# Four key copies of the preparation moved from VectorE to ScalarE, and ScalarE's order changed around them

### What does this kernel compute?

```python
q = (h @ Wq).reshape(b, s, 16, 16); k = (h @ Wk).reshape(b, s, 4, 16); v = (h @ Wv).reshape(b, s, 4, 16)   # h = layernorm(x)
q = rope(q); k = rope(k)                       # on the first 8 of 16 dimensions
x = x + softmax(q @ k.T / 4) @ v @ Wo          # all 1024 keys, 4 query heads for one key head
x = x + ffn0(layernorm(x))                     # weights made ternary by a threshold from mean(|w|)
x = x + windowed_attention(layernorm(x))       # 32 heads
x = x + ffn1(layernorm(x))                     # ternary weights, gelu
```

### What does the change do?

Tiles 4 to 7 are copied by ScalarE (`move_late_k`) and count on a semaphore `kT_late_moved`. The waits on the keys follow: the transposes of tiles 6 and 7 and slot 0 wait on the new semaphore. On ScalarE the copies and casts of tile 7 (`move_qkv(7)`, `qk_high(7)`) now stand ahead of `weight_sum(0)`, which stands between the key copies of tiles 5 and 6.

```diff
                 for o, h0, h1, ready, moved in groups[0 if u < QTILES else 2:]:
                     rows = min(P, SO - u * P) if ready is not kT_ready else P
-                    if ready is kT_ready and u > QTILES:
+                    if ready is kT_ready and u > QTILES + 2:
+                        e.wait_ge(kT_late_moved, u - 5)
+                    elif ready is kT_ready and u > QTILES:
                         e.wait_ge(moved, u - 1)
...
                 if n == 0:
-                    e.wait_ge(kT_moved, NK)
+                    e.wait_ge(kT_late_moved, NK // 2)
...
+            def move_late_k(u):
+                e.wait_ge(kT_ready, u + 1)
+                act.copy(KT[0:TW, :, u * P:(u + 1) * P],
+                         bank16(key_bank(u))[0:TW, 0:4 * P].rearrange("p (h s) -> p h s", h=4)).then_inc(kT_late_moved, 1)
...
             qk_high(6)
+            move_qkv(7)
+            move_late_k(4)
+            qk_high(7)
+            move_late_k(5)
             weight_sum(0)
-            move_qkv(7)
-            qk_high(7)
+            move_late_k(6)
+            move_late_k(7)
             for n in range(1, 4):
                 weight_sum(n)
...
             first_half_max(0)
             rope0(7)
-            move_k(4)
-            first_half_max(1)
-            move_k(5)
-            first_half_max(2)
-            move_k(6)
-            first_half_max(3)
-            move_k(7)
-            first_half_max(4)
+            for n in range(1, 5):
+                first_half_max(n)
```

More of the change, by code:

```diff
@@ L269, in build @@
         kT_moved = sem("kT_moved")
+        kT_late_moved = sem("kT_late_moved")
         half_ready = sem("half_ready")
```

### What does the profiler show before the change?

How to read it: one execution, slowest core, us unless ns; L and a number is a source line. 1 busy time by engine, 2 the same in 40 slices (tenths; PEclk the granted TensorE clock), 3 DMA queues, 4 the chain that set the end, 5 groups by cost and what they waited for, 6 DMA issues and landing times.

```text
span 188.1 us, 4521 instructions; the slowest of 8 cores (186.7 to 188.1 us)
## 1 busy us (share of the span) xinstructions
PE 175.5 (93%) x1697; PEld 105.4 (56%) x1697; DVE 151.9 (81%) x324; ACT 101.6 (54%) x234; POOL 111.5 (59%) x122
## 2 busy tenths in 40 slices
PE   7989977999999998999999999999999897999994
PEld 2447732454545544445555554765555676888772
DVE  6599879978797876579788898639999999887674
ACT  2147764579899769868484824333305322434440
POOL 6388410099999999960543629987376774613200
DMA  4829999999400000000000000221000220000001
GB/s 108 223 53 256 263 280 331 321 299 336 149 0 3 2 0 3 0 0 3 0 3 0 5 0 0 52 44 21 17 0 10 48 47 2 0 3 0 0 0 56
DMA packets 13684, 13.83 MB, mean 74 GB/s; under 512 B 5632, under 2 KB 12000, under 8 KB 13408
## 3 DMA queue, kind: packets, MB, share of 16 engines
q1 hardware_dynamic: 12960, 13.03, 24.9%
q10 hardware_dynamic: 704, 0.52, 1.1%
HBM read 12.24 MB, written 0.26 MB: 66 GB/s over the span
## 4 chain that ended last, share of the span: by engine, by line
POOL 28%; DVE 25%; PE 25%; issue 6%; ACT 1%; POOLq 0%; DVEq 0%; ACTq 0%
POOL work L1917 6%; POOL t L1915 6%; POOL t L1919 5%; PE psum L822 4%; PE psum L789 3%; PE psum L938 3%; PE psum L757 3%; DVE mneg L1520 3%; PE psum L744 2%; DVE area L1675 2%; DVE area L1673 2%; DVE mneg L1596 2%; DVE area L1653 2%; POOL area L1924 2%; PE psum L698 2%
## 5 line engine op out<-in xcount | busy, mean ns | idle before, releaser
L1304 ACT ACTIVATE area<-psum 128x320 f32<-128x320 f32 (+1 forms) x96 | 42.2, 496 | 9.9 <-PE psum L744 8.5
L1596 DVE TENSOR_REDUCE mneg<-psum 128x1 f16<-128x1024 f32 x31 | 37.1, 1220 | 9.5 <-PE psum L698 9.5
L744 PE MATMUL psum<-area 128*128 128x320 f16 (+1 forms) x96 | 27.7, 330 | 0.7 <-ACT area L1304 0.4
L757 PE MATMUL psum<-area 128*32 128x160 f32 (+1 forms) x512 | 22.3, 292 | 0.1
L698 PE MATMUL psum<-area 128*128 128x512 f16 x62 | 18.5, 381 | 0.2 <-DVE mneg L1520 0.2
L1915 POOL TENSOR_SCALAR t<-area,thr 128x1408 f16<-128x1408 f32 (+2 forms) x4 | 12.1, 3034 | 10.2 <-DVE thr L1531 10.1
L757 PEld LDWEIGHTS psum<-area 128*32 128x32 f32 x512 | 12.7, 109 | 9.2 <-issue 5.9
L744 PEld LDWEIGHTS psum<-area 128*128 128x128 f16 x96 | 9.0, 97 | 15.6 <-ACT area L1304 8.2
L1932 POOL TENSOR_TENSOR area<-area 128x512 f32<-128x512 f32 (+1 forms) x11 | 13.9, 1268 | 6.2 <-DVE area L1653 5.0
L938 PE MATMUL psum<-wo_s,area 128*128 128x256 f32 x64 | 15.1, 381 | 0.2 <-ACT area L1349 0.2
L515 POOL TENSOR_TENSOR area<-area 128x512 f32<-128x512 f32 x8 | 8.4, 1048 | 11.6 <-DVE area L1689 11.6
(11 more groups left out here) (154 smaller groups left out, 412.8 us busy)
## 6 DMA issues: line engine op xcount, KB each, us to landing
wq_s<-wq SPq DMA_DIRECT2D x1, 2048.0 KB, 12.2
area<-f1w SPq DMA_DIRECT2D x2, 1024.0 KB, 19.5
wo_s<-wo SPq DMA_DIRECT2D x1, 2048.0 KB, 23.6
area<-w SPq DMA_DIRECT2D x2, 704.0 KB, 8.3
area<-x_in SPq DMA_DIRECT2D x4, 256.0 KB, 7.5
area<-vals SPq DMA_DIRECT2D x32, 32.0 KB, 1.9
area<-w SPq DMA_DIRECT2D x1, 640.0 KB, 10.8
wk_s<-wk SPq DMA_DIRECT2D x1, 512.0 KB, 8.2
```

The lines of the kernel that those rows point to most:

```text
L744: MM(bank(score_bank(step, part))[:, 0:heads * group_size(step)], KT[:, j, kt * P:(kt + 1) * P], q, start=True, stop=True).then_inc(st_rea ...
L757: last = MM(psum[QD * h:QD * h + QD, 7, 0:n], V0[:, kt, GJ[r][1], :], prob0[:, step % PR, h * n:(h + 1) * n], start=(kt == 0), stop=(kt == ...
L1304: act.activation(prob0[:, step % PR, part * n:(part + 1) * n], bank(score_bank(step, part))[:, 0:n], ACT.Exp, scale=float(D0) ** -0.5).the ...
L1596: dve.tensor_reduce(mneg[:, which:which + 1], psum[:, b:b + 2, :], AX.XY, ALU.max, negate=True).then_inc(max_done, 1)
```

### How long did it take before?

| | before |
|---|---|
| time, median of 3 | 189.89 us (189.76 to 190.05) |
| profiled execution | 189.86 us, span of its slowest core 188.1 us (cores 186.7 to 188.1) |
| TensorE (PE) busy | 175.5 us, 93% |
| VectorE (DVE) busy | 151.9 us, 81% |
| ScalarE (ACT) busy | 101.6 us, 54% |
| GpSimd (POOL) busy | 111.5 us, 59% |
| PE, DVE, ACT, POOL busy from 24 to 30 us | 4.76, 4.70, 4.99, 0.85 us |
| PE, DVE, ACT, POOL busy from 37.8 to 60 us (22.2 us) | 21.98, 17.97, 19.32, 21.92 us |
| granted TensorE clock in these stretches | 1.00 |

### What was predicted before the run?

VectorE was taken to set the pace where the change acts, then GpSimd, with TensorE 98% busy. The first second-half maximum moving from 30.48 to about 29.7 us gave 0.8 us, hence 189.1 us, range 188.4 to 189.9.

### Faster or slower?

New time over old: 0.9964, so close to no change.

The changed kernel took 189.52 us (median of 20 runs, 189.15 to 189.99) against 190.03 us before, measured beside it (median of 20; a few of them were slowed by a disturbance of the chip, and the ratio leaves those out). The ratio is 0.9964, 95% interval 0.9950 to 0.9978, a gain of 0.2 to 0.5%, or 0.4 to 0.95 us.

The account below looks back on a forecast made before the run.

Parts of the forecast that it names:

- The forecast that the new start would be set by ScalarE: Second-half start: ScalarE's tile 5 copy ends at 26.8 us, weight sum 28.25, tiles 6 and 7 29.25; score about 29.3.
- Copies of 0.5 us: ScalarE's late key copies: one copy of 512 columns was estimated at 0.5 us.
- the size of the gain, 0.8 us: First second-half maximum on VectorE: it starts at about 29.7 us, not 30.48, and the whole rest moves with it.
- The forecast that nothing further on takes the gain back: After the second-half start: no later load wait or DVE-bound tail cancels the gain; time within 0.2% had chance 0.2.
- The way to the other side: ScalarE copies take near 0.9 us, last keys come at 30.5, what follows slips 0.5 us: 190.4 us; slower, chance 0.09.
- The forecast that the weight sums would end before they are wanted: ScalarE's three other weight sums end near 32.8 us, before the totals want them; the row copy is later too.

Follow-up runs that it names:

- the second: The interval of the gain when the unaltered changed kernel was timed again against the kernel before, beside the variants on one chip: 189.53 against 189.95 us, ratio 0.9972.

### Why the time fell, and why by less than was forecast

The change made the kernel 0.5 us faster (189.52 against 190.03 us, ratio 0.9964, interval 0.9950 to 0.9978), where 0.8 us (189.1 us from 189.89) had been forecast. The times alone don't refute 0.8 us: the first interval, 0.4 to 0.95 us, holds it, and the second, 0.32 to 0.76 us, just leaves it out. That the gain is smaller is read from the traces. The stated range, 188.4 to 189.9 us, was wide enough for either. The cause of the gain is that the last keys reach KT earlier, so that the scores over keys 512 to 1023 begin 4.77 us after the very first score and not 5.19 us. GpSimd's ternary work and the attention behind it start 0.44 us earlier, and 0.37 us of that is left at the end of the last residual addition. From the start of those scores to the ternary work there are 7.77 to 7.80 us before, after, and with either part of the change alone.

**What held the second half before.** Two things in a row on one path: ScalarE's first weight sum (1.37 us, and 0.19 us to read its result) stood ahead of tile 7's copies, so the rope of tile 7 began 1.44 us after the first score, with 0.34 us of idle VectorE before it; then VectorE did four key copies of 0.33 us and the maxima alternately. Each part of the change takes away one of the two, and each alone is enough for the gain: with the order alone changed the kernel took 189.47 us and the ternary work began 0.44 us earlier; with the copies alone moved it took 189.36 us and that work began 0.69 us earlier. Together they don't add up and give 0.25 us less than the move alone, because the new order puts the weight sum before ScalarE's last two copies. That this is so was seen by putting it behind them: the second half then began 0.55 us earlier still (4.22 us after the first score, 189.41 us), and the next limit in that stretch was TensorE's own order.

**The forecast that the new start would be set by ScalarE was right.** The forecast said that ScalarE's copy of tile 5, the weight sum and the copies of tiles 6 and 7 would follow each other and that the second half would begin about 4.85 us after the first score (29.3 less 24.45). The trace after shows that order, and 4.77 us. Copies of 0.5 us had been estimated; two in a row took 1.05 us. The Trainium skill, page "VectorE: DVE Perf Modes", section "The TRN2 errata", gives the cost of such a copy: on ScalarE, from PSUM, 172 cycles and the number of columns divided by a mode factor, at 1.2 GHz. With a factor of 1, which that page of the Trainium skill doesn't state for ScalarE, 512 columns come to an estimate of 570 ns. The trace of the changed kernel has a mean of 574 ns for the single copy, and agrees with that.

**The term that was off is the size of the gain, 0.8 us, through its starting point.** The old start was taken from the slowest core of the profile before, where VectorE idled 0.71 us before the rope and the second half began 5.56 us after the first score. That core was not like the others. It alone waited for the raw weights to land before its first weight sum (0.27 us idle, and 0.10 us of overlap lost), which put the rope and all behind it 0.37 us later; on the other seven cores the ternary work began 12.98 or 12.99 us after the first score, on this one 13.35. For that core 0.8 us would have been right (13.35 to 12.55), for the others it was 0.44. Nor did it decide the slowest time much: its span was 188.1 us, that of the next core 188.0.

**The forecast that nothing further on takes the gain back was nearly right.** In the change and its three variants (the order alone, the move alone, the first weight sum behind the last key copy) the ternary work began 0.44 to 0.69 us earlier than before, and what was left of it at the end of the last residual addition was less by 0.01 to 0.07 us (0.44 and 0.37 for the change, 0.44 and 0.43 for the order alone, 0.69 and 0.62 for the move alone). The way to the other side, copies of 0.9 us on ScalarE, did not come about. The forecast that the weight sums would end before they are wanted held for the change (behind them ScalarE's copy of the row of maxima still waits 1.21 us for TensorE), but with little to spare: with the first sum put behind the last key copy the four sums ended 1.0 us later, stood in the chain, and took back 0.37 of the 0.55 us gained.

**What stays open.** The times agree with 0.4 to 0.7 us for every version and don't rank them: the intervals of the ratios overlap almost wholly. That the move alone is 0.25 us better than the whole change is shown by the traces only. Of the 0.51 us between the medians (0.68 us by the ratio) the traces of typical cores account for 0.37. The rest may be runs in which a core waits for the raw weights, as one did before, or the spread of the cores' starts; it was not tested. On average over the runs of the experiments, on one chip, the slowest core's span fell by 0.45 us (188.18 to 187.73) and the median core's by 0.53 us (187.70 to 187.17).

### What carries over to other kernels?

Before a stall read on the slowest core goes into a sum, look at the same stretch on the other cores, counted from an event that both share: a wait for a load may be on one core only (here one in eight), and a change that removes it wins that only on the core that had it. When a change takes two obstacles off one path, price each alone; here either gave the whole gain, and the reordering on top of the move cost 0.25 us of it in the traces, since it put a weight sum before the copies that the others wait for. And when an engine that looks half idle gets work at a hand-over, what counts is what stands in front of that work in its order, not its busy share.

### What did the runs show that was not expected?

Counted from a shared event the cores agree very closely: in each profile of a changed version seven or eight cores of eight reach GpSimd's first ternary operation within 0.02 us of each other, while their first scores started up to 1.4 us apart (23.54 to 24.90 us with the order alone changed). A shift of 0.2 us in the preparation, which the times of the whole kernel can't show (the interval of a ratio is about 0.5 us wide), is plain in such distances.
